# Macaron block on 8 cores: the scan's last two batches by units, and the second FFN's inverse deviation applied behind its first matmuls

### What is the reference?

```python
def layernorm(x): return (x - mean(x)) / sqrt(var(x) + 1e-5)

def ffn(h):                                   # H 256, 16 experts of width 176, 2 shared
    scores = sigmoid(h @ gate_weight.T)
    comb = 2.5 * normalised_top6(scores, grouped_choice(scores + bias))
    out = sum over experts e of comb[:, e] * ((silu(h @ gate[e].T) * (h @ up[e].T)) @ down[e].T)
    return out + (silu(h @ sg.T) * (h @ su.T)) @ sd.T

def attn(h):                                  # 16 heads of 16 channels
    r, k, v, g = projections of h mixed with the token before; g = sigmoid(g)
    S = 0                                     # per head: 16 x 16
    for t: o[t] = r[t] @ (S + u * k[t] v[t]^T);  S = w * S + k[t] v[t]^T
    return layernorm((o * g) @ Wo.T) * ln_w + ln_b

x = x + 0.5 * ffn(layernorm(x))
x = x + attn(layernorm(x))
x = x + 0.5 * ffn(layernorm(x))
```

### What was edited?

Batches 6 and 7 are both scanned by units. GpSimd takes both r products of batch 6, unit by unit; VectorE takes both of batch 7. TensorE waits for each of the four units by itself. In the second FFN's norm VectorE subtracts only the mean; the inverse deviation is computed after that and becomes the scale of Silu (half of it that of the router's Tanh) and a second factor in the product with the up values.

```diff
+SPLIT_AT = BATCHES - 2
 ...
-            for b in range(BATCHES):
+            for b in range(SPLIT_AT + 1):
                 pool.wait_ge(scan_done, b + 1)
                 if b >= RS:
                     pool.wait_ge(sum_done, b - RS + 1)
-                units = 1 if b == BATCHES - 1 else UB
-                nc.gpsimd.tensor_tensor(by_unit(rs(b))[:, 0:units], by_unit(state[:, b % 2])[:, 0:units],
-                                        all_units(r_t[:])[:, 0:units], ALU.mult).then_inc(rs_done, 1)
+                if b < SPLIT_AT:
+                    nc.gpsimd.tensor_tensor(by_unit(rs(b)), by_unit(state[:, b % 2]), all_units(r_t[:]),
+                                            ALU.mult).then_inc(rs_done, 1)
+                else:
+                    for u in range(UB):
+                        pool.wait_ge(scan_done, SPLIT_AT + u + 1)
+                        nc.gpsimd.tensor_tensor(by_unit(rs(b))[:, u], by_unit(state[:, b % 2])[:, u], r_t[:],
+                                                ALU.mult).then_inc(rs_done, 1)
 ...
+                    act.wait_ge(rstd_halved, 1)
                     nc.scalar.activation(tanh_again[:, 0, :], G[STEPS_1 % 2][:, I * N_SHARED:I * N_SHARED + E], ACT.Tanh,
-                                         scale=0.5).then_inc(tanh_done, 1)
+                                         scale=half_rstd[:]).then_inc(tanh_done, 1)
 ...
-                nc.scalar.activation(sil[:, s % SR, 0:n], G[s % 2][:, 0:n], ACT.Silu).then_inc(sil_done, 1)
+                if s < STEPS_1:
+                    nc.scalar.activation(sil[:, s % SR, 0:n], G[s % 2][:, 0:n], ACT.Silu).then_inc(sil_done, 1)
+                else:
+                    act.wait_ge(ln_rstd, N_F2 + 1)
+                    nc.scalar.activation(sil[:, s % SR, 0:n], G[s % 2][:, 0:n], ACT.Silu,
+                                         scale=rstd[:, N_F2 % 2:N_F2 % 2 + 1]).then_inc(sil_done, 1)
 ...
-                nc.vector.tensor_tensor(inter[:, s % NR, 0:n], sil[:, s % SR, 0:n], U[s % 2][:, 0:n],
-                                        ALU.mult).then_inc(inter_done, 1)
+                if s < STEPS_1:
+                    nc.vector.tensor_tensor(inter[:, s % NR, 0:n], sil[:, s % SR, 0:n], U[s % 2][:, 0:n],
+                                            ALU.mult).then_inc(inter_done, 1)
+                else:
+                    nc.vector.scalar_tensor_tensor(out=inter[:, s % NR, 0:n], in0=U[s % 2][:, 0:n],
+                                                   scalar=rstd[:, N_F2 % 2:N_F2 % 2 + 1], in1=sil[:, s % SR, 0:n],
+                                                   op0=ALU.mult, op1=ALU.mult).then_inc(inter_done, 1)
 ...
-            def last_times_r():
-
-                dve.wait_ge(scan_done, BATCHES + 1)
-                dve.wait_ge(sum_done, BATCHES - RS)
-                nc.vector.tensor_tensor(by_unit(rs(BATCHES - 1))[:, UB - 1], by_unit(state[:, (BATCHES - 1) % 2])[:, UB - 1],
-                                        r_t[:], ALU.mult).then_inc(rs_last, 1)
+            def last_times_r(u):
+
+                b = BATCHES - 1
+                dve.wait_ge(scan_done, SPLIT_AT + UB + u + 1)
+                dve.wait_ge(sum_done, b - RS + 1)
+                nc.vector.tensor_tensor(by_unit(rs(b))[:, u], by_unit(state[:, b % 2])[:, u], r_t[:],
+                                        ALU.mult).then_inc(rs_last, 1)
 ...
-            for b in range(1, BATCHES - 1):
+            for b in range(1, SPLIT_AT):
                 outer(b + 1)
                 scan(b, 0, UB)
                 for work in between.get(b, ()):
                     work()
+            outer(BATCHES - 1)
+            for b in range(SPLIT_AT, BATCHES):
+                for u in range(UB):
+                    scan(b, u, 1)
             for u in range(UB):
-                scan(BATCHES - 1, u, 1)
-            last_times_r()
+                last_times_r(u)
             gate_sums()
 ...
             norm_stats(N_F2, x[:, OWN, :])
-            norm_scale(N_F2, x[:, OWN, :], h[:, 1, :], ln_h)
+            dve.wait_ge(ln_mv, N_F2 + 1)
+            nc.vector.tensor_scalar(h[:, 1, :], x[:, OWN, :], mv[:, N_F2 % 2, 0:1], None, ALU.subtract).then_inc(ln_h, 1)
+            norm_rstd(N_F2)
+            nc.vector.tensor_scalar(half_rstd[:], rstd[:, N_F2 % 2:N_F2 % 2 + 1], 0.5, None,
+                                    ALU.mult).then_inc(rstd_halved, 1)
             h_low(True)
 ...
-                    if (b, u) == (BATCHES - 1, UB - 1):
-                        pe.wait_ge(rs_last, 1)
+                    if b == BATCHES - 1:
+                        pe.wait_ge(rs_last, u + 1)
                     else:
-                        pe.wait_ge(rs_done, b + 1)
+                        pe.wait_ge(rs_done, b + 1 + u * (b == SPLIT_AT))
```

More of the change, by code:

```diff
@@ L206, in macaron @@
         mv = sb("mv", [P, 2, 2])
+        half_rstd = sb("half_rstd", [P, 1])
         sd = sb("sd", [P, 2])
@@ L292, in macaron @@
                              "it_hi_done", "it_lo_done", "down_done"))
-        ffn_added = sem("ffn_added")
+        ffn_added, rstd_halved = sem("ffn_added"), sem("rstd_halved")
         (ha_done, ha_pre, xx_done, xx_pre_done, xm_done, xm_pre_done, xm_g_done, pre_scaled, g_scaled, ru_done,
```

### Where does the old version spend its time?

How to read it: one execution, slowest core, us unless ns; L and a number is a source line. 1 busy time by engine, 2 the same in 40 slices (tenths; PEclk the granted TensorE clock), 3 DMA queues, 4 the chain that set the end, 5 groups by cost and what they waited for, 6 DMA issues and landing times.

```text
span 130.7 us, 2337 instructions; the slowest of 8 cores (129.5 to 130.7 us)
## 1 busy us (share of the span) xinstructions
PE 120.6 (92%) x860; PEld 111.6 (85%) x860; DVE 85.9 (66%) x169; ACT 62.2 (48%) x115; POOL 42.5 (33%) x50
## 2 busy tenths in 40 slices
PE   5969999997999999998988999996879999999992
PEld 5949999996899999998986899884679888888991
DVE  0675999789966696658567699997363674430441
ACT  3545666595446663564398869600017223131220
POOL 4010000556236423433652268968100031232200
PEclk9995999999999999999999999999999999999999
DMA  4999974565687427993000000000000000000001
GB/s 98 179 295 285 337 217 95 124 267 164 168 233 215 131 75 212 223 315 130 0 0 0 0 0 0 5 3 0 0 3 0 5 0 0 0 0 0 5 0 40
DMA packets 4187, 12.50 MB, mean 96 GB/s; under 512 B 592, under 2 KB 1232, under 8 KB 4048
## 3 DMA queue, kind: packets, MB, share of 16 engines
q1 hardware_dynamic: 3888, 12.19, 32.5%
q10 hardware_dynamic: 288, 0.16, 0.4%
HBM read 12.22 MB, written 0.13 MB: 94 GB/s over the span
## 4 chain that ended last, share of the span: by engine, by line
PE 70%; DVE 10%; POOL 7%; DMA 5%; issue 4%; ACT 3%; SPq 0%; DVEq 0%; POOLq 0%; ACTq 0%
PE Y L1025 7%; PE Y L1027 6%; PE Y L1026 6%; PE G L1025 5%; DMA raw<-in_w 5%; PE G L1082 5%; PE G L1026 5%; PE U L1082 4%; PE G L1027 4%; PE U L1025 4%; PE U L1026 4%; PE U L1027 4%; POOL raw L421 4%; DVE w_lo L707 3%; PE G L1086 2%
## 5 line engine op out<-in xcount | busy, mean ns | idle before, releaser
L721 DVE TENSOR_TENSOR inter<-sil,U 128x512 f32<-128x512 f32 (+2 forms) x21 | 13.2, 628 | 20.9 <-POOL sil L385 14.2
L707 DVE TENSOR_TENSOR w_lo<-raw,w_hi 128x1024 fp32r<-128x1024 f32 (+2 forms) x21 | 24.0, 1157 | 1.4 <-ACT w_hi L496 1.3
L503 ACT ACTIVATE sil<-G 128x512 f32<-128x512 f32 (+2 forms) x21 | 11.5, 550 | 25.7 <-PE G L1027 16.4
L1025 PE MATMUL Y<-w_hi,turned_sb 128*128 128x256 f32 x75 | 21.9, 292 | 0.9 <-DVE w_lo L707 0.4
L1026 PE MATMUL Y<-w_hi,turned_sb 128*128 128x256 f32 x75 | 20.9, 279 | 0.0
L1027 PE MATMUL Y<-w_lo,turned_sb 128*128 128x256 f32 x75 | 20.9, 279 | 0.0
L385 POOL TENSOR_TENSOR sil<-sil,cb 128x512 f32<-128x512 f32 (+1 forms) x9 | 13.6, 1515 | 20.8 <-ACT sil L503 20.8
L496 ACT CAST w_hi<-raw 128x1024 fp32r<-128x1024 f32 (+2 forms) x20 | 18.9, 963 | 1.2 <-DMA raw<-in_w 1.1
L1025 PEld LDWEIGHTS Y<-w_hi,turned_sb 128*128 128x128 f32 x75 | 14.2, 189 | 1.9 <-issue 1.0
L1025 PE MATMUL G<-h_hi,w_hi 128*128 128x256 f32 x48 | 14.2, 297 | 0.7 <-DVE w_lo L707 0.7
L385 POOL TENSOR_TENSOR sil<-sil,comb 128x512 f32<-128x512 f32 (+1 forms) x5 | 5.4, 1079 | 27.0 <-DVE comb L822 14.7
(11 more groups left out here) (178 smaller groups left out, 266.4 us busy)
## 6 DMA issues: line engine op xcount, KB each, us to landing
raw<-in_w SPq DMA_DIRECT2D x15, 512.0 KB, 5.1
aw<-in_aw SPq DMA_DIRECT2D x1, 1280.0 KB, 10.7
raw<-in_w SPq DMA_DIRECT2D x3, 384.0 KB, 6.7
raw<-in_w SPq DMA_DIRECT2D x3, 256.0 KB, 4.6
cst<-in_consts SPq DMA_DIRECT2D x1, 514.5 KB, 7.3
x<-in_x ACTq DMA_DIRECT2D x1, 128.0 KB, 3.1
x<-in_x SPq DMA_DIRECT2D x1, 128.0 KB, 2.9
power_t<-in_decay_rows SPq DMA_DIRECT2D x1, 128.0 KB, 7.2
```

What stands on the lines that cost most here:

```text
L503: nc.scalar.activation(sil[:, s % SR, 0:n], G[s % 2][:, 0:n], ACT.Silu).then_inc(sil_done, 1)
L707: nc.vector.tensor_tensor(piece(w_lo, i), raw[:, i % RAW, 0:n], piece(w_hi, i).bitcast(F32), ALU.subtract).then_inc(lo_done, 1)
L721: nc.vector.tensor_tensor(inter[:, s % NR, 0:n], sil[:, s % SR, 0:n], U[s % 2][:, 0:n], ALU.mult).then_inc(inter_done, 1)
L1025: nc.tensor.matmul(out, m_h, w_h, start=first, stop=False)
```

### How long did it take before?

| what | value |
|---|---|
| median of 3 runs | 132.66 us (132.63 to 132.72) |
| the profiled execution | 132.58 us, span of its slowest core 130.7 us |
| spans of the 8 cores | 129.5 to 130.7 us |
| TensorE busy | 120.6 us, 92% of the span |
| VectorE, ScalarE, GpSimd busy | 85.9, 62.2, 42.5 us |
| chain that ended last | TensorE 70%, VectorE 10%, GpSimd 7%, DMA 5%, issue 4%, ScalarE 3% |
| granted clock of TensorE, 40 slices | full in all but the fourth, which has 5 tenths |
| scan's last scans, gate, Wo | 87.9 to 94.1 us of the span |
| second FFN, first gate matmul to last down matmul | 99.0 to 128.1 us; TensorE busy 9 tenths in most slices |
| `product` of the second FFN, 128 x 512, tensor_tensor | 0.69 us |
| scalar_tensor_tensor on 128 x 256 with one operand in PSUM (L996) | 0.48 us |
| tensor_tensor on 128 x 256 with one operand in PSUM (L937) | 0.42 us |

### Faster or slower?

Faster: a run takes 0.84% less time than it did.

| | before | after |
|---|---|---|
| median of 6 runs each | 132.64 us (132.36 to 133.07) | 131.51 us (131.22 to 131.86) |
| ratio | | 0.9916, 95% interval 0.9893 to 0.9938 |
| profiled execution, slowest core's span | 132.58 us, 130.7 us | 131.40 us, 129.6 us |
| spans of the 8 cores | 129.5 to 130.7 us | 128.2 to 129.6 us |

What follows compares the result with a forecast made beforehand. The prediction took a serial stretch, each engine waiting for the one before, ahead of a fixed second FFN as the bound. Scan 0.55 plus norm 0.53 gave 1.1 us off 132.66, thus 131.55 us, range 131.2 to 132.1.

Steps and rivals of the forecast that it cites:

- the scan: End of the scan: TensorE starts batch 6 earlier and runs nearly without a gap from 89.85, saving 0.5 to 0.6 us.
- the norm: Second FFN's norm: needing only the mean, the token operation starts with the root, 96.97 instead of 97.50, saving 0.53 us.
- Both parts of the change lie on the path: Serial stretch before the second FFN: cuts come off the end, since that FFN is a fixed run of TensorE work.
- The strongest way to slower: TensorE at half clock for one 3.3 us slice, giving back some 1.6 us, ending at 133.2; slower had chance 0.03.

### Why the prediction had the time right by luck, with one term wrong and one missing

The forecast was 131.55 us (131.2 to 132.1), the measured median 131.51. The time agrees this closely by luck, because two misses cancelled: the scan gave 0.35 us less than its 0.55, and a gain of 0.36 us that no term of the forecast held came in from elsewhere. The terms have to be judged one by one. The main cause of the measured 1.1 us is a shorter serial stretch between the last scans and the second FFN, 9.96 us in place of 11.10. Of that, 0.59 us come from the norm, 0.36 us from an idle gap of VectorE that the change took away by accident, and 0.20 us from the scan.

**Both parts of the change lie on the path, and the second FFN behind them is fixed.** Right. From the first gate matmul to the end the cores took 31.67 to 31.83 us before and 31.67 to 31.78 after.

**The norm: the token operation starts with the root, not behind the reciprocal, 0.53 us.** Right in mechanism, and 0.06 us too small. With only the second FFN's part of the change put into the kernel before, the stretch got 0.58 us shorter and the kernel took 131.98 us (ratio 0.9944, 0.9924 to 0.9964). The further 0.06 us is the token operation itself: 0.35 us with the subtraction alone, 0.41 with the scale. The dearer Silu (0.69 for 0.60 us) and product (0.75 for 0.69 us) cost nothing: from the first gate matmul to the end the time is the same. The Trainium skill, "ScalarE: Activation LUTs", section "What ACT_TABLE_LOAD costs", puts an operand with one value per partition at about 93 ns for an activation; the trace agrees, with 0.69 against 0.60 us.

**The scan: TensorE starts on batch 6 earlier, and VectorE's two products of 0.43 us come in time, 0.5 to 0.6 us.** This is the step that failed. TensorE did start earlier, but the first of the two products took 0.89 us, so TensorE waited for it, and the part from the last scans to the gate got only 0.20 us shorter. The prediction priced both products at the 0.43 us of the kernel before and did not ask what GpSimd does once it has one product less. In the kernel before, VectorE's product began 0.15 us ahead of GpSimd's half product, and it was GpSimd's that took longer, 0.91 us. In the kernel after, GpSimd goes on to its add of the norm's bias to x, 0.73 us long, which formerly came behind VectorE's product; now it begins 0.1 us ahead of the first one, and VectorE's takes longer. With that add held back until the products were done, and all else of the change in place, they took 0.40 and 0.42 us, that part got another 0.49 us shorter, and the kernel took 130.84 us, 0.9865 of the time before (0.9843 to 0.9888). The scan's part is thus worth 0.69 us without the collision, more than forecast, and the collision took 0.49 of it back. That the engine that begins second is the one that is held up fits both pairs; no run turned the order round with the same two instructions. By the Trainium skill, "SBUF — State Buffer", section "Who interferes with whom", a VectorE instruction with two inputs in SBUF contends with a GpSimd instruction that reads SBUF; the trace agrees, with 0.89 us for a product that takes 0.40 alone, and it ended about 0.3 us behind the add. A small misreading had no part in this: TensorE's end of batch 5 was read as 89.8 us, where the row gives 89.89 (88.76 + 1.13).

**The gap: not foreseen, 0.36 us.** In the kernel before, VectorE stood idle for 0.39 us between its reciprocal and the residual, with all inputs done. The scan's part of the change alone removed it, though it changes nothing at that place, and the norm's part alone left it. One or two instructions of one column without any use, put ahead of VectorE's wait for the last sum in the kernel before, removed it too (132.08 us with two, ratio 0.9950, 0.9931 to 0.9970). The same two put behind the residual left it as it was, which rules out the tile they write and the length of the program. So the gap hangs on what VectorE executes ahead of that place, and the change, with two more VectorE instructions there, took it away. That it is their number that counts is the likelier reading and not shown: in every run that lost the gap VectorE's idle time ahead of the gate was shorter too (0.89 us with the scan's part, 1.74 and 1.68 with one and two small instructions), and in every run that kept it that time was 1.81 us as before. What the engine does in the gap the runs don't show either. The Trainium skill, "Runtime: NRT & Kernel Launch", section "Instruction fetch mechanics", says that an engine's instructions are fetched in blocks and that crossing from one to the next is mostly hidden; that this gap is such a crossing was not tried.

**The strongest way to slower, a lower clock grant for a slice:** did not happen; the granted clock was full on all cores in the profiled execution of the kernel after, and 0.997 or more in the others.

### What carries over to other kernels?

When a change takes work from an engine's queue, look at what stands next in that queue and at which moment it now starts: here an add with more than 3 us of slack moved onto a product with none, and one wait that put it back gained half a microsecond. Subtract stage by stage between two traces even where the total is as forecast, since a right sum can hide a wrong term. An idle time on the path behind an engine's own result, the same on every core and with nothing left to wait for, may go away with one instruction more ahead of it, as here; measure a change's own gain apart from that.

### What did the runs show of the hardware?

- VectorE's 128 x 256 product with both inputs in SBUF took 0.40 to 0.44 us, and 0.89 us when it began 0.1 us behind a GpSimd add that also has two SBUF inputs. GpSimd's half product took 0.91 us when it began 0.15 us behind VectorE's product, which then took its 0.43 us; with no product of VectorE beside it, it took 0.73 us.
- VectorE idled for 0.39 us at one place of its program, on all 8 cores alike, and one more instruction of one column ahead of VectorE's wait for the last sum took the idle time away. The same instructions behind that place did not.
- Silu with a scale of one value per partition took 0.69 us on 128 x 512, without 0.60 us; VectorE's subtraction of one value per partition on 128 x 256 took 0.35 us, with the scale as a second value per partition 0.41 us.
